# A local attention whose values are weighed and projected out two pairs of heads at a time

## The edit

The values of two pairs are weighed in every even step (pairs j-4 and j-3), the two results lie side by side in one PSUM bank, one copy takes both to SBUF, and the output of two pairs is projected in every odd step. The turned probabilities have four buffers in place of two. The layer norm of the sequence before moves one step later. The diff, with the lines on TensorE and VectorE that do this (ScalarE's own copy of the turned probabilities and its waits are changed as VectorE's are):

```diff
         probs = sb("a_probs", [P, 2, 2, COLS])
-        pT = sb("a_pT", [P, 2, 2, COLS])
+        pT = sb("a_pT", [P, 4, 2, COLS])
         nmax, den, rden = sb("a_nmax", [P, 2, 2, 2]), sb("a_den", [P, 2, 2, 2]), sb("a_rden", [P, 2, 2, 2])
-        oT = sb("a_oT", [P, 2, SEQ])
+        oT = sb("a_oT", [P, 2, 2, SEQ])
         mask = sb("a_mask", [P, 2, 3, P])
...
 
-        TURN_LAG, WEIGH_LAG, OUT_LAG, H_AT = 2, 3, 4, 3
+        TURN_LAG, WEIGH_LAG, OUT_LAG, H_AT = 2, 4, 5, 3
+        TWOS = PAIRS // 2
         V_PARTS = 4
...
                 def weigh_values(b, p, c):
-                    n = times(pe, b, PAIRS)
-                    pe.wait_ge(pTa_ok, n + (c + 1))
-                    pe.wait_ge(pTv_ok, n + (c + 1))
+                    n, n2 = times(pe, b, PAIRS), times(pe, b, TWOS)
+                    pe.wait_ge(pTa_ok, n + (c + 2))
+                    pe.wait_ge(pTv_ok, n + (c + 2))
                     if c == 0:
                         pe.wait_ge(va_ok, times(pe, b, 2) + 2)
                         pe.wait_ge(vv_ok, times(pe, b, 2) + 2)
-                    wait(pe, oT_ok, n + c)
-                    for w in range(WIN):
-                        for g in range(2):
-                            r = slice(g * HD, (g + 1) * HD)
-                            mm = pe.matmul(b_o[r, w * P:SEQ], vals[:, p, w, c * P + g * HD:c * P + (g + 1) * HD],
-                                           pT[:, c % 2, g, 2 * w * P:2 * w * P + (2 - w) * P], start=(w == 0), stop=(w == 1),
-                                           skip_group_check=True)
+                    wait(pe, oT_ok, n2 + c // 2)
+                    for k in (c, c + 1):
+                        for w in range(WIN):
+                            for g in range(2):
+                                r = slice(g * HD, (g + 1) * HD)
+                                mm = pe.matmul(b_o[r, (k % 2) * SEQ + w * P:(k % 2 + 1) * SEQ],
+                                               vals[:, p, w, k * P + g * HD:k * P + (g + 1) * HD],
+                                               pT[:, k % 4, g, 2 * w * P:2 * w * P + (2 - w) * P], start=(w == 0), stop=(w == 1),
+                                               skip_group_check=True)
                     mm.then_inc(o_ps, 1)
 
                 def project_out(b, c):
-                    pe.wait_ge(oT_ok, times(pe, b, PAIRS) + (c + 1))
+                    pe.wait_ge(oT_ok, times(pe, b, TWOS) + (c // 2 + 1))
                     if c == 0:
                         wait(pe, s_ok, b)
-                    for w in range(WIN):
-                        mm = pe.matmul(b_attn[:, w * P:(w + 1) * P], oT[:, c % 2, w * P:(w + 1) * P], m.w_out[:, c, :],
-                                       start=(c == 0 and w == 0), stop=(c == PAIRS - 1), skip_group_check=True)
+                    for k in (c, c + 1):
+                        for w in range(WIN):
+                            mm = pe.matmul(b_attn[:, w * P:(w + 1) * P], oT[:, (c // 2) % 2, k % 2, w * P:(w + 1) * P], m.w_out[:, k, :],
+                                           start=(k == 0 and w == 0), stop=(k == PAIRS - 1), skip_group_check=True)
                     mm.then_inc(attn_ps, 1)
...
                         at = late(b, j, WEIGH_LAG, heads, before)
-                        if at:
+                        if at and j % 2 == 0:
                             weigh_values(at[0], p if j >= WEIGH_LAG else 1 - p, at[1])
...
                         at = late(b, j, OUT_LAG, heads, before)
-                        if at:
+                        if at and j % 2 == 1:
                             project_out(*at)
...
                             norm(b + 1)
-                        if before and j == 5:
+                        if before and j == 6:
                             deviation(b - 1)
...
                 def keep_probs(b, c):
-                    n = times(v, b, PAIRS)
                     v.wait_ge(t_ps, times(v, b, 2 * PAIRS) + (2 * c + 2))
-                    wait(v, o_ps, n + (c - 1))
-                    v.tensor_copy(pT[:, c % 2, 1, :], b_t[1][:, 0:COLS]).then_inc(pTv_ok, 1)
+                    wait(v, o_ps, times(v, b, TWOS) + (c // 2 - 1))
+                    v.tensor_copy(pT[:, c % 4, 1, :], b_t[1][:, 0:COLS]).then_inc(pTv_ok, 1)
 
                 def keep_outT(b, c):
-                    n = times(v, b, PAIRS)
-                    v.wait_ge(o_ps, n + (c + 1))
-                    wait(v, attn_ps, n + (c - 1))
-                    v.tensor_copy(oT[:, c % 2, :], b_o[:, 0:SEQ]).then_inc(oT_ok, 1)
+                    n = times(v, b, TWOS)
+                    v.wait_ge(o_ps, n + (c // 2 + 1))
+                    wait(v, attn_ps, n + (c // 2 - 1))
+                    v.tensor_copy(oT[:, (c // 2) % 2].rearrange("p k t -> p (k t)"), b_o[:]).then_inc(oT_ok, 1)
 
...
                     v.wait_ge(v_ps, times(v, b, V_PARTS) + (k + 1))
-                    wait(v, o_ps, times(v, b, PAIRS) - PAIRS)
+                    wait(v, o_ps, times(v, b, TWOS) - TWOS)
                     v.tensor_copy(vals[:, p, k // 2, (k % 2) * 512:(k % 2 + 1) * 512], b_v[:]).then_inc(vv_ok, 1)
 
                 def add_out(b):
                     b2 = times(v, b, 2)
-                    v.wait_ge(attn_ps, times(v, b, PAIRS) + PAIRS)
+                    v.wait_ge(attn_ps, times(v, b, TWOS) + TWOS)
                     wait(v, x_ok, b)
...
                         at = late(b, j, WEIGH_LAG, heads, before)
-                        if at:
+                        if at and j % 2 == 0:
                             keep_outT(*at)
...
                             keep_v(b + 1, 1 - p, j - H_AT - 1)
-                        if before and j == OUT_LAG - 1:
+                        if before and j == 4:
                             add_out(b - 1)
-                        if before and j == OUT_LAG:
+                        if before and j == 5:
                             statistics(b - 1)
-                        if before and j == OUT_LAG + 2:
+                        if before and j == 7:
                             layernorm_out(b - 1)
```

More of the change, by code:

```diff
@@ L435, in keep_v @@
                     act.wait_ge(v_ps, times(act, b, V_PARTS) + (k + 1))
-                    wait(act, o_ps, times(act, b, PAIRS) - PAIRS)
+                    wait(act, o_ps, times(act, b, TWOS) - TWOS)
                     act.activation(vals[:, p, k // 2, (k % 2) * 512:(k % 2 + 1) * 512], b_v[:], ACT.Copy).then_inc(va_ok, 1)
@@ L450, in keep_probs @@
                 def keep_probs(b, c):
-                    n = times(act, b, PAIRS)
                     act.wait_ge(t_ps, times(act, b, 2 * PAIRS) + (2 * c + 1))
-                    wait(act, o_ps, n + (c - 1))
-                    act.activation(pT[:, c % 2, 0, :], b_t[0][:, 0:COLS], ACT.Copy).then_inc(pTa_ok, 1)
+                    wait(act, o_ps, times(act, b, TWOS) + (c // 2 - 1))
+                    act.activation(pT[:, c % 4, 0, :], b_t[0][:, 0:COLS], ACT.Copy).then_inc(pTa_ok, 1)
                 def step(b, p, heads, before, front):
```

## The program it belongs to

```python
h = x * rsqrt(mean(x * x, -1) + EPS) * norm_w
q, k, v = (proj(w) for w in (w_q, w_k, w_v))      # 16 heads of 64
# windows of 128 tokens: each token sees its own window up to itself ...
ll = where(causal, einsum('bhnqd,bhnkd->bhnqk', qw, kw) * HD**-0.5, NEG)
# ... and those of the 32 top-scored tokens of its sequence that lie before it
_, idx = top_k((h @ scorer_w + scorer_b)[..., 0], 32)
lg = where(idx <= pos, einsum('bhsd,bhgd->bhsg', q, kg) * HD**-0.5, NEG)
attn = softmax(concat([ll, lg], -1), -1)
o = attn[..., :W] @ vw + attn[..., W:] @ vg
return x + o.reshape(b, s, 1024) @ w_out
```

## Where the time went without the edit

| | before |
|---|---|
| time, median of 3 runs | 2669.43 us (2668.81 to 2672.75) |
| profiled execution, and its span | 2674.1 us, 2672.4 us |
| TensorE busy | 2289.7 us, 86% |
| VectorE busy | 2079.9 us, 78% |
| ScalarE busy | 1590.3 us, 60% |
| GpSimd busy | 909.5 us, 34% |

### Profiler output for the unedited kernel

How to read it: one execution, slowest core, us unless ns; L and a number is a source line. 1 busy time by engine, 2 the same in 40 slices (tenths; PEclk the granted TensorE clock), 3 DMA queues, 4 the chain that set the end, 5 groups by cost and what they waited for, 6 DMA issues and landing times. The chain is left out here.

```text
span 2672.4 us, 57613 instructions
## 1 busy us (share of the span) xinstructions
PE 2289.7 (86%) x16845; PEld 1567.3 (59%) x16845; DVE 2079.9 (78%) x5250; ACT 1590.3 (60%) x4296; POOL 909.5 (34%) x1283
## 2 busy tenths in 40 slices
PE   2999999999999999989796049999999999966665
PEld 1777777777777777767464025555555555534444
DVE  6788888888888888756453668888888888859997
ACT  2666666666666666644232337777777777744444
POOL 2444444444444444457113701111111111125665
PEclk9999999999999999989898559999999999988988
DMA  7200000000000000001221100000000000000000
GB/s 226 63 1 0 0 0 0 0 0 0 0 0 0 0 0 0 0 20 40 72 74 54 53 1 2 0 0 0 0 0 0 0 0 0 1 1 14 14 16 20
DMA packets 49405, 44.83 MB, mean 17 GB/s; under 512 B 6513, under 2 KB 40370, under 8 KB 49330
## 3 DMA queue, kind: packets, MB, share of 16 engines
q1 hardware_dynamic: 42114, 29.59, 3.8%
q0 software_dynamic: 6016, 13.64, 1.7%
q10 hardware_dynamic: 1200, 0.67, 0.1%
HBM read 23.96 MB, written 19.92 MB: 16 GB/s over the span
## 5 line engine op out<-in xcount | busy, mean ns | idle before, releaser
L485 POOL TENSOR_TENSOR a_probs<-a_probs,a_rden 128x256 f32<-128x256 f32 (+1 forms) x512 | 412.1, 826 | 642.0 <-DVE a_rden L525 642.0
L446 ACT ACTIVATE a_probs<-a_masked,a_nmax 128x128 f32<-128x128 f32 (+1 forms) x1024 | 450.5, 448 | 1.2 <-DVE a_nmax L519 1.2
L1618 DVE TENSOR_REDUCE q_nmax<-ps 128x2 f32<-128x512 f32 x512 | 348.2, 689 | 49.9 <-PE ps L1304 37.2
L514 DVE TENSOR_TENSOR a_masked<-ps,a_mask 128x768 f32<-128x768 f32 x256 | 245.1, 957 | 155.9 <-PE ps L364 137.6
L1459 ACT ACTIVATE gate_up<-ps 128x512 f32<-128x512 f32 x512 | 298.6, 609 | 98.3 <-PE ps L1329 93.2
L432 ACT ACTIVATE a_qkT<-ps 128x512 f32<-128x512 f32 x256 | 153.0, 598 | 324.4 <-PE ps L354 324.4
L519 DVE TENSOR_REDUCE a_nmax<-a_masked 128x2 f32<-128x256 f32 (+1 forms) x512 | 259.1, 548 | 8.9
L1496 POOL TENSOR_TENSOR q_qn<-q_qn,q_q_stack 128x256 f32<-128x256 f32 x64 | 43.0, 672 | 579.4 <-ACT q_q_stack L1433 579.4
L364 PE MATMUL ps<-a_qkT 64*128 64x128 f32 (+1 forms) x2048 | 237.2, 350 | 1.4 <-ACT a_qkT L432 1.4
L388 PE MATMUL ps<-a_pT,pool_a 128*64 128x256 f32 (+1 forms) x2048 | 223.0, 338 | 1.7 <-DVE a_pT L531 1.2
L1304 PE MATMUL ps<-pool_a 128*128 128x256 bf16 x1024 | 200.3, 278 | 22.7 <-DVE pool_a L1577 10.0
(11 more groups left out here) (279 smaller groups left out, 4764.9 us busy)
## 6 DMA issues: line engine op xcount, KB each, us to landing
sorted_x<-pool_a SPq DMA_DIRECT2D x5, 1024.0 KB, 9.6
e_x<-sorted_x SPq DMA_DIRECT2D x80, 64.0 KB, 1.8
sorted_y<-e_y POOLq DMA_DIRECT2D x40, 128.0 KB, 2.2
gate_up<-in_gate_up SPq DMA_DIRECT2D x1, 4096.0 KB, 14.0
out<-f_o SPq DMA_DIRECT2D x32, 128.0 KB, 1.8
sorted_x<-b_rows,slot POOLq DMA_INDIRECT x64
sorted_x<-pool_a SPq DMA_DIRECT2D x16, 64.0 KB, 1.5
pool_a<-sorted_y,slot POOLq DMA_INDIRECT x64, 2.5
```

Source lines behind the costliest of these rows:

```text
L446: e = act.activation(probs[:, c % 2, g, part], masked[:, c % 2, g, part], ACT.Exp, bias=nmax[:, c % 2, w, g:g + 1], accum_out=den[:, c % 2 ...
L485: g.tensor_tensor(part, part, spread(rden[:, c % 2, w, :], (w + 1) * P), ALU.mult).then_inc(p_ok, 1)
L514: v.tensor_tensor(masked[:, c % 2], b_s[:, :, 0:COLS], across(row, 2), ALU.add).then_inc(masked_ok, 1)
L1618: v.tensor_reduce(nmax[:, :, h], b_rows[h % 2].rearrange("p (w t) -> p w t", w=WIN), AX.X, ALU.max, negate=True).then_inc(max_ok, 1)
```

## Timing with the edit

| | before | after |
|---|---|---|
| time, median of 11 runs each | 2672.49 us (2668.61 to 2673.76) | 2663.03 us (2660.87 to 2664.85) |
| profiled execution, and its span | 2674.1 us, 2672.4 us | 2663.71 us, 2662.0 us |
| TensorE busy | 2289.7 us | 2272.1 us |
| VectorE busy | 2079.9 us | 2056.2 us |

A forecast was written before the change was run, and what follows sets the result against it. The prediction took TensorE to bound the first attention. From 2669.4 us, 25 us less for array-shape changes and 13 us more for scores waiting gave net 12 us less: 2658 us, range 2640 to 2676.

The forecast's parts named there:

- What bounds the stretch: First attention: TensorE bounds it, busy 360 of 360 us (VectorE 290, ScalarE 241), so only the matrix stream counts.
- a change of shape: TensorE's array switching between 128*128, 64*128 and 128*64 in attention steps: 0.19 us each, 25 us less in all.
- the rate of the turning: Turning the probabilities runs six 128-column matmuls in 0.65 us, 0.108 each; at that rate a step's groups take 3.24 us.
- the equal division: In each 3.82 us attention step, the missing 0.58 us was split over three array-shape switches, 0.19 us each.
- the loss at the scores: Steps 0 and 2: scores wait about 0.2 us for the copy of queries and keys, 13 us more in all.
- the count of changes: Array-shape switches per two attention steps: six before, five after, as the odd step goes from scores straight to the projection.

## Review

### Why the prediction was nearly right, and which terms were off

**The main cause.** The gain comes from the values alone. With them weighed two pairs at a time and the output projected one pair a step, the 31 intervals between sequences were 20.1 us shorter than before and the kernel took 2659.32 us (ratio 0.9946). What is saved is one change of TensorE's array shape (the rows and columns of the array that one matmul uses, as 64*128 in the profile's lines) in every two steps, between the scores (64*128) and the values (128*64): 0.15 us each, since the values of two pairs take 1.45 us in a row and 0.80 each apart. With the second pair's values moved behind the projection of queries and keys, the second group took 0.80 again and the kernel 2698.43 us; with the two adjacent and each behind waits of its own, they took 1.45 and the kernel 2659.96.

**What bounds the stretch: right.** In the middle of the attention TensorE was busy for 360 of 360 us before and for 359.34 after. VectorE's single copy of 512 columns saved busy time (290 to 285 us) that moved nothing: the run with the groups apart kept that copy and was the slowest of all.

**Mechanism right, size off: a change of shape.** A step of the kernel before takes 0.58 us more than its matmuls would at the rate of the turning; I laid this on three changes of shape, 0.19 each, and so 25 us on 128 double steps. The one removed measured 0.15, which is 19 us. The step that failed was the equal division. At the same rate the values of the kernel before are 0.15 too long (0.80 for 0.65), the scores 0.21 (0.86 for 0.65), the projections of queries and keys and of the output 0.11 each (0.97 for 0.86, 0.54 for 0.43). With the values in twos only their 0.15 went; scores that no values follow still take 0.85 to 0.86. How the other 0.43 divides, the runs show only in part.

The trace shows what goes with the cost: at a change the first load of weights begins only as its own group starts, after 0.17 to 0.33 us of idle loader, while inside one shape a load begins up to 0.22 us ahead of its matmuls. That the late load makes the cost is a reading of these lines; no run tests it by itself. By the Trainium skill (TensorEngine Tiling (Array Packing), Key Properties), "Changing tiling mode (not just tile) drains the TensorE"; the runs agree that a change costs time, with 0.15 us for the one removed and 0.31 for two added.

**Mechanism right, size off: the loss at the scores.** I charged 0.2 us to steps 0 and 2, where scores now follow the turning of the probabilities and wait for the copy of queries and keys: 13 us. From the turning's start to the scores it is 0.86 us in place of 0.65, so 0.21 more. But 0.09 of it is the change of shape into the scores, which the count of changes already held: a value projection ahead of the scores, with the copy long done, takes the same 0.09 more (0.95 in place of 0.86), and the merged projection of the output pays it once in place of twice (0.99 in place of 1.08). Only 0.12 is waiting: 2 x 0.12 x 32 = 8 us. With the projection merged alone the kernel took 2680.73 us (ratio 1.003), with 7.0 us more in 31 intervals.

**Left out: the drain.** The prediction had no term for the end of the attention, where the last sequence runs out with one step more of lag. From the mark of the last sequence to the last normalized rows it took 61.1 us in place of 59.8, 1.3 us more.

**The sum.** -19 + 8 + 1.3 is -10 us, where the prediction had -25 + 13 = -12. Both terms were too large, 25 for 19 and 13 for 8, and had opposite signs, so the total came close partly by luck. The attention ends 11.6 us earlier, the span is 10.4 us shorter and the runs say 6 to 11. Of the 5 us between the forecast of 2658 and the measured 2663.03, 3 lie in the starting point: the kernel before took 2669.43 us as the median of three runs and 2672.49 of eleven.

**What stays open.** Behind the attention no instruction was changed, yet the rest took 1512.4 us before, 1513.6 after, and between 1510.5 and 1517.1 in the four other profiles. A spread of that size is already there where the second attention starts, 392.3 to 399.1 us into this rest in the six profiles. No run here says why; it is why small differences of whole kernels are better read from the stage.

### What to carry to other kernels

When TensorE is full and a loop mixes array shapes, count the changes of shape in a period, and group matmuls of one shape across iterations. Merging groups that already have a neighbour of their shape gained nothing here. Before moving a group away, see what it hid: here the projection covered a copy that the next scores need, and the better half of the change would have left it there. Measure one change of shape in the trace by its start-to-start times, not by dividing all that is missing to an ideal stream.

### What the runs showed of the hardware

A change of shape costs at both of its ends. With the second pair's values moved between the projection of queries and keys and the turning, that projection took 1.06 us in place of 0.96, the values 0.80 in place of 0.65 right behind other values, and the turning behind them 0.71 in place of 0.65. A change of tiles without a change of shape shows no such cost: between the turning and the projection of the output, all of 128*128, the value projection of the kernel before takes 0.86 us for 1024 columns (520.76 to 521.62), and the turning 0.65 for 768, the same rate. Semaphore waits that are already met cost TensorE nothing that can be seen, even between two groups whose matmuls run back to back (1.45 us with them and without).
